# Retention stage with scores copied out by ScalarE, decay applied on the way out of PSUM, halved key sums and batched head roots

### Which function is being tuned?

```python
Dmat = gammas[:, None, None] ** jnp.abs(n[:, None] - n[None, :])
Q = _xpos(jnp.einsum('bsd,hde->bhse', X, W_Q), False)
K = _xpos(jnp.einsum('bsd,hde->bhse', X, W_K), True)
V = jnp.einsum('bsd,hde->bhse', X, W_V)
scores = jnp.einsum('bhse,bhte->bhst', Q, K)
p = jax.nn.softmax(scores, axis=-1) * Dmat[None]
Y = jnp.einsum('bhst,bhte->bhse', p, V)
Yg = jnp.moveaxis(Y, 1, 2).reshape(-1, H, DH)
mu = Yg.mean(axis=-1, keepdims=True)
var = Yg.var(axis=-1, keepdims=True)
Yn = ((Yg - mu) * jax.lax.rsqrt(var + 1e-05)).reshape(-1, H * DH)
Yn = (Yn * gn_weight + gn_bias).reshape(b, s, H * DH)
G = X @ W_G
return G * jax.nn.sigmoid(G) * Yn @ W_O
```

### What was edited?

The retention is rewritten, its mathematics rearranged but kept. ScalarE copies the scores from PSUM to a ring of three tiles in SBUF, and VectorE reads them there. TensorE turns the exponentials directly, and VectorE multiplies by the decay while it takes them out of PSUM. The sum over the keys is halved three times on GpSimd, with a last sum of nine on VectorE. The mean over each head is taken out of V's weights, and the division by the key sum is gone: the head norm does not change when Y is scaled, so the sum's square times epsilon is added to the variance instead. The 11 steps of the inverse root run on VectorE once for four groups. The layer norm's mean is taken out of the weights, and its scale is in a diagonal matrix with which `turn_x` multiplies. The class token's keys are gathered for four images into one transpose, one product with `own` and one set of mixing matmuls. Y is in two PSUM buffers, and ScalarE copies it out and squares it. GpSimd applies the head norm and the gate. All ticks are written out, a group spans up to 11 of them, and the last groups' output alternates between two pairs of PSUM banks. Unchanged steps, declarations and the changed indices of single lines are left out of the diff here.

```diff
+    PART, PARTS = 16, 3
+    YB, SW, SR = 6, 10, 3
...
+        sc = [m.sb(f"t_sc{i}", [S, 2, HP, S]) for i in range(SR)]
+        ex = [m.sb(f"t_ex{i}", [S, G, HP, 2 * S]) for i in range(2)]
+        p_cls = [m.sb(f"t_pcls{i}", [S, G, 32]) for i in range(2)]
+        half, quarter = m.sb("t_half", [S, G * NH, 32]), m.sb("t_quarter", [S, G * NH, 16])
+        p_s, p_t = m.ps("t_ps", [S, 2, 512]), m.ps("t_pt", [128, 512])
+        p_y = [m.ps(f"t_py{i}", [S, G * NH, DH]) for i in range(2)]
+        turned_p = p_t[:, 0:(HP + 1) * S].rearrange("p (a b) -> p a b", b=S)
+        cls_values = p_t[:, (HP + 1) * S:(HP + 1) * S + D]
...
+        LAST, TAIL = 10, NG - 6
+        def turned_into(g):
+            return pm1 if g > TAIL and g % 2 else pm0
+        def out_into(g):
+            return pm2 if g > TAIL and g % 2 else pm0
+        def early(g):
+            return g if g < TAIL else -1
+        def late(g):
+            return g if g >= TAIL else -1
...
+                def scaled_identity(p):
+                    wait(dve, s["x_turned"], (p - PARTS + 1) * NB)
+                    nc.vector.tensor_tensor(diag[p % PARTS][:], bc(ident_cls[:], 1, PART), bc(st["rstd"][:, p * PART:(p + 1) * PART], 2, C),
+                                            ALU.mult).then_inc(s["diag_made"], 1)
...
-                def norm(g, p, j2):
...
+                def shift(g, j):
+                    n = g * G + j
+                    q = n % 2
+                    dve.wait_ge(s["scores_kept"], n + 1)
+                    nc.vector.tensor_reduce(neg[q][:], sc[n % SR][:], X, ALU.max, negate=True).then_inc(s["maxed"], 1)
+                    dve.wait_ge(s["maxed"], n + 1)
+                    wait(dve, s["exped"], n - 1)
+                    nc.vector.tensor_tensor(lg[q][:], sc[n % SR][:], bc(neg[q][:], 3, S), ALU.add).then_inc(s["shifted"], 1)
...
+                def fade(g, j):
+                    n = g * G + j
+                    dve.wait_ge(s["p_turned"], n + 1)
+                    wait(dve, s["mixed"], n - 1)
+                    last = nc.vector.tensor_tensor(pt[n % 2][:], turned_p[:, 0:HP, :], decay[:], ALU.mult)
+                    if j == G - 1:
+                        last = nc.vector.tensor_tensor(pt_cls[:], bc(turned_p[:, HP, :], 1, G), decay_cls[:], ALU.mult)
+                    last.then_inc(s["pt_kept"], 1)
+                def keep_v_cls(g):
+                    wait(dve, s["mixed"], (g - 1) * G)
+                    nc.vector.tensor_tensor(v_cls[g % 2][:], cls_values, own[:], ALU.mult).then_inc(s["v_cls_ready"], 1)
+                def variance(g):
+                    wait(dve, s["root_steps"], ROOT * (g // NB - 1))
+                    dve.wait_ge(s["summed"], g + 1)
+                    nc.vector.tensor_reduce(tot[:], part[g % 2][:], X, ALU.add).then_inc(s["totalled"], 1)
+                    dve.wait_ge(s["squared"], g + 1)
+                    nc.vector.tensor_reduce(ss[:], sq[:], X, ALU.add).then_inc(s["squares_added"], 1)
+                    dve.wait_ge(s["totalled"], 3 * g + 1)
+                    nc.vector.tensor_tensor(tot_sq[:], tot[:], tot[:], ALU.mult).then_inc(s["totalled"], 1)
+                    dve.wait_ge(s["totalled"], 3 * g + 2)
+                    nc.vector.tensor_tensor(tot_sq[:], tot_sq[:], eps[:], ALU.mult).then_inc(s["totalled"], 1)
+                    dve.wait_ge(s["squares_added"], g + 1)
+                    dve.wait_ge(s["totalled"], 3 * g + 3)
+                    nc.vector.tensor_tensor(ve[g // NB % 2][:, g % NB, :], ss[:], tot_sq[:], ALU.add).then_inc(s["ve_ready"], 1)
+                def head_roots(q):
+                    dve.wait_ge(s["ve_ready"], (q + 1) * NB)
+                    wait(dve, s["yh_ready"], (q - 1) * NB)
+                    inverse_root(nc, dve, rs[q % 2][:].rearrange("p a b -> p (a b)"), ve[q % 2][:].rearrange("p a b -> p (a b)"), root[:],
+                                 s["root_steps"], q * ROOT)
...
-                def total(j):
-                def divide(g, p, j2):
-                def center(g, p, j2):
-                def head_norm(g, p, j2):
...
-                ticks(dve, NG, [
-                    (3, shift(0)), (4, total(3)), (2, rotate_q), (5, center),
-                    (3, shift(1)), (3, total(0)), (2, rotate_k), (5, variance), (7, statistics),
-                    (3, shift(2)), (6, affine), (3, total(1)), (0, norm),
-                    (3, shift(3)), (6, add), (2, keep_v_cls), (2, gate), (3, total(2)), (5, head_norm), (4, divide)])
...
+                for t in range(NG + LAST + 1):
+                    if t % NB == 0 and t // NB + 1 < B // PART:
+                        scaled_identity(t // NB + 1)
+                    run(shift, t - 2, 0)
+                    run(rotate_q, t - 1)
+                    run(fade, t - 3, 1)
+                    run(variance, t - 4)
+                    if t % NB == NB - 1 and 4 <= t < NG + 4:
+                        head_roots(t // NB - 1)
+                    run(shift, t - 2, 1)
+                    run(rotate_k, t - 1)
+                    run(fade, t - 3, 2)
+                    run(shift, t - 2, 2)
+                    run(statistics, early(t - 9))
+                    run(fade, t - 3, 3)
+                    run(shift, t - 2, 3)
+                    run(add, early(t - 8))
+                    run(add, late(t - 9))
+                    run(statistics, late(t - 10))
+                    run(fade, t - 2, 0)
+                    run(keep_v_cls, t - 2)
+                    run(gate, t - 1)
...
+                def head_norm(g):
+                    pool.wait_ge(s["root_steps"], (g // NB + 1) * ROOT)
+                    wait(pool, s["y_turned"], g - 1)
+                    nc.gpsimd.tensor_tensor(yh[g % 2][:], y[g % YB][:], bc(rs[g // NB % 2][:, g % NB, :], 2, DH), ALU.mult).then_inc(s["yh_ready"], 1)
+                def total(g):
+                    e = ex[g % 2][:].rearrange("p a i c -> p (a i) c")
+                    pool.wait_ge(s["exped"], (g + 1) * G)
+                    wait(pool, s["p_turned"], (g - 1) * G)
+                    ends = e[:, :, 0::2 * S - 1].rearrange("p (j i) a -> p j i a", i=HP)
+                    nc.gpsimd.tensor_copy(p_cls[g % 2][:, :, 0:NH].rearrange("p j (i a) -> p j i a", a=2), ends).then_inc(s["cls_gathered"], 1)
+                    keys = e[:, :, 1:2 * S - 1].rearrange("p i (a k) -> p i a k", a=2)
+                    nc.gpsimd.tensor_tensor(half[:].rearrange("p (i a) k -> p i a k", a=2), keys[:, :, :, 0:32], keys[:, :, :, 32:NP], ALU.add).then_inc(s["halved"], 1)
+                def total_rest(g):
+                    r = part[g % 2]
+                    wait(pool, s["totalled"], 3 * g - 3)
+                    pool.wait_ge(s["cls_gathered"], g + 1)
+                    nc.gpsimd.tensor_copy(r[:, :, 8].rearrange("p (j h) -> p j h", h=NH), p_cls[g % 2][:, :, 0:NH])
+                    pool.wait_ge(s["halved"], 2 * g + 1)
+                    nc.gpsimd.tensor_tensor(quarter[:], half[:, :, 0:16], half[:, :, 16:32], ALU.add).then_inc(s["halved"], 1)
+                    pool.wait_ge(s["halved"], 2 * g + 2)
+                    nc.gpsimd.tensor_tensor(r[:, :, 0:8], quarter[:, :, 0:8], quarter[:, :, 8:16], ALU.add).then_inc(s["summed"], 1)
...
-                def fade(j):
-                def power(part):
...
+                def gated(g):
+                    pool.wait_ge(s["u1_ready"], g + 1)
+                    wait(pool, s["out_made"], g - 1)
+                    nc.gpsimd.tensor_tensor(u[g % 2][:], u1[g % 2][:], swish[:, g % SW, :], ALU.mult).then_inc(s["u_ready"], 1)
+                for t in range(NG + LAST):
+                    run(head_norm, t - 8)
+                    run(add_q, t - 1)
+                    run(total, t - 3)
+                    run(gated, t - 8)
+                    run(add_k, t - 1)
+                    run(total_rest, t - 3)
...
+                def square(g):
+                    act.wait_ge(s["mixed"], g * G + G)
+                    wait(act, s["squares_added"], g)
+                    nc.scalar.activation(sq[:], p_y[g % 2][:], ACT.Square, scale=DH ** -0.5).then_inc(s["squared"], 1)
+                def keep_y(g):
+                    wait(act, s["yh_ready"], g - YB + 1)
+                    nc.scalar.copy(y[g % YB][:], p_y[g % 2][:]).then_inc(s["y_kept"], 1)
+                def keep_scores(g, j):
+                    n = g * G + j
+                    act.wait_ge(s["scored"], n + 1)
+                    wait(act, s["shifted"], n - SR + 1)
+                    nc.scalar.copy(sc[n % SR][:], scores).then_inc(s["scores_kept"], 1)
+                def exponent(g, j):
+                    n = g * G + j
+                    act.wait_ge(s["shifted"], n + 1)
+                    wait(act, s["summed"], g - 1)
+                    wait(act, s["p_turned"], (g - 1) * G)
+                    nc.scalar.activation(ex[g % 2][:, j].rearrange("p (a b) (c k) -> p a (b c) k", a=2, c=2), lg[n % 2][:], ACT.Exp).then_inc(s["exped"], 1)
...
```

(221 more changed lines are left out.)

221 lines of the change are left out of this document (65 added, 156 removed).

### Where does the old version spend its time?

One profiled execution on the slowest core, in us unless ns is written; L12 is line 12 of the kernel. 1 busy time (PEld: TensorE's weight loads), 2 busy tenths in 40 slices (PEclk: granted clock), 3 DMA queues, 4 the chain that ended last, 5 costly groups with the idle time before them and its releaser, 6 DMA issues. The chain is left out here.

```text
span 1796.1 us, 29904 instructions
## 1 busy us (share of the span) xinstructions
PE 1600.8 (89%) x9750; PEld 1219.2 (68%) x9750; DVE 1413.2 (79%) x2605; ACT 994.6 (55%) x2094; POOL 848.8 (47%) x764
## 2 busy tenths in 40 slices
PE   6999978885989968998998989999587999999999
PEld 5777757774984745665665656665486877777777
DVE  6888868884763777999999999997544788788786
ACT  6766635552224425555555555554132887788786
POOL 0000001113860016677777777776530776667675
PEclk9999989996559979998999989997585999999999
DMA  9988910001440000000000000000100544444542
GB/s 353 342 328 334 341 55 1 1 2 51 112 103 24 1 17 1 1 1 0 0 0 0 0 0 0 0 0 1 41 9 15 125 97 94 98 98 95 105 97 49
DMA packets 68772, 134.47 MB, mean 75 GB/s; under 512 B 26594, under 2 KB 39411, under 8 KB 62396
## 3 DMA queue, kind: packets, MB, share of 16 engines
q1 hardware_dynamic: 68668, 133.15, 25.1%
HBM read 124.31 MB, written 8.82 MB: 74 GB/s over the span
## 5 line engine op out<-in xcount | busy, mean ns | idle before, releaser
L1514 POOL TENSOR_TENSOR n_hsp<-n_hs,n_hsp 128x512 fp32r<-128x512 f32 (+1 forms) x204 | 277.2, 1362 | 174.6 <-ACT n_hsp L1577 168.7
L1533 DVE TENSOR_TENSOR n_hs<-n_ph,n_gate 128x512 f32<-128x512 f32 (+1 forms) x272 | 175.8, 660 | 84.3 <-ACT n_ph L1571 77.6
L1597 PE MATMUL n_ph<-n_xs,n_w 128*128 128x512 f32 (+1 forms) x816 | 231.8, 393 | 5.7 <-DMA n_b<-in_b2m 4.5
L1597 PE MATMUL n_py<-n_hsp,n_w 128*128 128x512 f32 (+1 forms) x816 | 226.8, 387 | 0.7 <-POOL n_hsp L1514 0.6
L1571 ACT ACTIVATE n_ph<-n_ph,n_b 128x512 f32<-128x512 f32 (+1 forms) x272 | 174.6, 642 | 53.0 <-PE n_ph L1597 52.4
L1046 POOL TENSOR_TENSOR t_pd<-t_ex,decay 65x512 f32<-65x512 f32 x128 | 191.1, 1493 | 24.0 <-ACT t_ex L1103 24.0
L412 POOL TENSOR_TENSOR a_pr<-a_ex,a_inv 65x260 f32<-65x260 f32 x32 | 19.7, 616 | 386.3 <-DVE a_inv L395 386.3
L1057 POOL TENSOR_TENSOR t_rs<-t_ve,minus_half 65x16 f32<-65x16 f32 x64 | 187.6, 2932 | 21.0 <-DVE t_ve L996 20.6
L145 DVE TENSOR_TENSOR tok_xl<-tok_x,tok_xh 128x2560 fp32r<-128x2560 f32 (+2 forms) x80 | 171.6, 2178 | 23.6 <-ACT tok_xh L139 23.6
L1597 PEld LDWEIGHTS n_ph<-n_xs,n_w 128*128 128x128 f32 x816 | 149.4, 191 | 46.9 <-DVE n_hs L1533 13.4
L1577 ACT CAST n_hsp<-n_hs 128x512 fp32r<-128x512 f32 (+1 forms) x272 | 162.0, 596 | 24.4 <-DVE n_hs L1533 22.6
(11 more groups left out here) (219 smaller groups left out, 3526.8 us busy)
## 6 DMA issues: line engine op xcount, KB each, us to landing
tok_x<-in_patches SPq DMA_DIRECT2D x48, 1280.0 KB, 6.2
n_gate<-gates_by_expert SPq DMA_DIRECT2D x60, 512.0 KB, 4.8
tok_x<-in_patches SPq DMA_DIRECT2D x16, 768.0 KB, 5.2
weighted_rows<-r_woh SPq DMA_DIRECT2D x16, 260.0 KB, 3.5
selt<-weighted_rows SPq DMA_DIRECT2D x16, 260.0 KB, 3.2
out<-n_ho SPq DMA_DIRECT2D x32, 130.0 KB
n_gate<-gates_by_expert SPq DMA_DIRECT2D x8, 320.0 KB, 5.0
r_idxb<-chosen_rows SPq DMA_DIRECT2D x16, 130.0 KB
```

The costliest lines, as they stand in the source:

```text
L1514: nc.gpsimd.tensor_tensor(hsp[n % HB][1][:, c], hs[n % HS][:, c], hsp[n % HB][0][:, c], ALU.subtract).then_inc(low_by_pool, 1)
L1533: nc.vector.tensor_tensor(hs[n % HS][:, c], p_h[n % 4][:, c], gate[e // 2][:, e % 2, c], ALU.mult).then_inc(scaled, 1)
L1597: ins = nc.tensor.matmul(out, w[i], x[j], start=first and i + j == 0, stop=last and i == 1)
```

### What were the times without the change?

| what | value |
| --- | --- |
| time before, median of 3 | 1802.93 us (1796.79 to 1813.34) |
| profiled execution, time | 1797.92 us |
| its span | 1796.1 us |
| busy share of the span: TensorE, VectorE, ScalarE, GpSimd | 89%, 79%, 55%, 47% |
| first to last exponential of the retention | 673.3 to 1263.4 us |
| mean granted TensorE clock, 800 to 1000 us | 0.94 of full speed |

### What did the forecast say?

TensorE was taken as the bound at 16.3 us a group: 2.2 us saved in each of 32 groups, 70 us, less about 6 us for pipeline and setup, gives 64 us saved and 1739 us, range 1700 to 1770.

### Did it help?

New time over old: 1.144, so slower.

The changed kernel takes 2063.64 us (median of 4 runs), the kernel before 1800.66 us on the same chip (median of 4, the three of 1802.93 us and one more): ratio 1.144, 95% interval 1.138 to 1.150. It is 263 us slower.

The account below looks back on a forecast made before the run.

Parts of the forecast that it names:

- The step that failed: Middle of the retention: TensorE loses its waits, and its 16.8 us of work a group become the new bound.
- the wait for the shifted scores: TensorE's wait in each group for VectorE's shift, forecast as replaced by a wait for ScalarE's score copy.
- The rival: ScalarE's in-order copy, wait for shift, exponential, next copy stretches a group to 19.5 us: 1840 us; slower-side chance 0.06.
- 12.5 us of work a group: VectorE in the retention: about 17.2 us a group, loses about 8.7 us, gains about 4 us.
- 12 to 13 us: ScalarE's work a group after trading its PSUM copies of P for four score copies and two of Y.
- GpSimd's halving sums: Key sums moved to GpSimd, estimated at 10 us a group; it loses two powers of 2.9 us and the decay.
- The deeper pipeline and the setup: Added cost of a deeper pipeline and of setting up centred weights, about 6 us, taken off the 70 us saved.
- 16.3 us of TensorE work: TensorE's expected time a group in the retention, below 16.8 us because some of that was stretched by waiting.
- three small transposes: TensorE's only forecast saving of work in each group; it otherwise keeps almost all its work.

### Why was the prediction wrong?

The forecast was 1739 us, 3.5% faster; measured were 2063.6 us, 14.4% slower.

**The main cause.** ScalarE was put between the scores and everything that needs them, in a queue that stands still. Its copy of V into a buffer of two tiles waits for the last mixing matmuls near the end of TensorE's tick, and the rewrite put half of K's masking and the copy of the fourth image's scores behind it. VectorE's shift (the subtraction of the row maximum) waits for that score copy, its addition to `h` stands behind the shift, and TensorE's turn of the next input x needs the PSUM bank that the addition reads. So TensorE stood 5.9 us a group before that turn where it had stood 1.0. With a third V buffer and nothing else the kernel took 1888.1 us: 175.5 of the 263 us. With the scores read from PSUM again, and nothing else undone, it took 1894.0 us, and with both 1839.0 us. With the addition moved ahead of the shift it took 1947.6 us, and the wait moved to the next scores.

**The second cause.** GpSimd's first halving of the keys holds up VectorE's square of the key sum, which lasts 2.18 us a group where its shortest was 0.17, ahead of K's rotation, and TensorE waits 3.0 us a group before V. With the first halving cut from 1024 to 64 elements a row the kernel took 1969.8 us, 93.9 us less; on top of the third buffer and the scores read from PSUM the same cut took 1839.0 to 1757.3 us. The cut does not free the path wholly: the square and the product with epsilon behind it fell from 2.8 us together to about 1.0, for the next GpSimd operation, of 0.74 us, holds up one or the other. The Trainium skill, page "SBUF — State Buffer", section "Who interferes with whom", says that a VectorE instruction with two SBUF inputs contends with a GpSimd instruction that reads SBUF. The trace agrees: the square beside the halving of 2.40 us ends 0.04 us after it, and the subtraction of the maximum takes 916 ns on average from SBUF and 696 ns from PSUM.

**The step that failed** was that TensorE loses its waits and its 16.8 us of work a group become the new bound. It compared busy sums: after the change no engine was to have more work in a group than TensorE, so TensorE's sum was taken for the period. That holds only if no ring of waits through the queues is longer. The period became 26.8 us with TensorE busy for 18.4 of them (136.96 / 200 x 26.8). I had put the wait for the shifted scores down as replaced by one for ScalarE's copy, and priced that at nothing, without asking what stands ahead of that copy in ScalarE's queue and what that waits for.

**The rival was near in kind, too small and on another path.** It was ScalarE's serial chain of copy, shift and exponential, at 19.5 us a group and 1840 us, with a chance of 6%. The chain that was measured does not run from image to image but through the wait at the copy of V, the addition and the bank that the turn of x shares with it.

**The clock followed the waits.** TensorE's granted clock fell to 0.73 over the stretch, and the turn of x took 1.94 us after its wait. With matmuls filling that wait the turn's own took 275 ns each for 421 ns, the clock over the stretch was 0.82, and the whole gained only 29 us. The clock behind the other wait stayed low in that run, so 29 us is what was measured and not a bound on the clock's share.

**The prices.** VectorE was to have 12.5 us of work a group and had 15.2 us, blocked time included; with the halving cut, the third buffer and scores read from PSUM it had 12.9 us (151.28 / 200 x 17.1). ScalarE was priced at 12 to 13 us and measured 11.1 us. GpSimd's halving sums, estimated at 10 us, took 4.7 us (2.39 + 1.27 + 1.06): their length in itself was no matter, their place beside VectorE's products was. The deeper pipeline and the setup were priced at 6 us, and the tower outside the stretch grew by about 7.

**With the three obstacles taken away** (third V buffer, scores read from PSUM, first halving cut short) the kernel took 1757.3 us, inside the range of 1700 to 1770 us, but part of that is luck. The forecast had 16.3 us of TensorE work a group and no waits. Measured were 14.4 us of work (168.37 / 200 x 17.1) and 2.6 us of waits for the shift (30.4 / 200 x 17.1). The work was mis-sized mostly because the forecast took the class token's saving for three small transposes: its matmuls went from 4.2 us a group ((18.4 + 16.9 + 9.5) / 200 x 18.6) to 1.6 ((11.7 + 4.7 + 2.6) / 200 x 17.1). The two errors nearly cancel. That run also leaves out most of the key sum: it shows where the loss lay, not a finished kernel.

Left open: how the 306 us between the changed kernel and that run divide. The third buffer saves 175.5 us alone. Reading the scores from PSUM saves 170 alone, another 49 after the buffer, or 72 after buffer and cut (1829.0 to 1757.3). The cut saves 59 to 94 us by what else is undone. They overlap, and no single split is right. Reading from PSUM also makes the subtraction shorter and takes four copies a group off ScalarE, and no run parts these from the place of the copies in the queue; the third buffer and the moved addition are the runs that change the queue's waits alone.

### What carries over to other kernels?

Before work is moved to an engine with time to spare, write down what stands ahead of it in that engine's queue and what each of those steps waits for: the new step inherits all of it, and so does everyone who waits for it. When no engine is full in the profile after, follow the longest wait of the engine that used to be full, line by line, to the first step that waited for work at the end of that engine's own tick; one more buffer there is a cheap test, and took 175.5 us off here. Keep small VectorE operations with both inputs in SBUF off a chain that others wait for while a long GpSimd operation runs. And when a sum of prices comes true, check its terms: here the work was too high and the waits too low.

### What did the runs show of the hardware?

- A VectorE product of 65x32 from SBUF lasted 2.18 us beside a GpSimd addition of 65x1024 and 0.17 us at its shortest; with that addition cut to 65x64 it lasted 0.18 us, or 0.85 us where the next GpSimd operation, of 0.74 us, ran beside it. VectorE's reductions (670 to 681 ns in all 32 groups) and its products that read PSUM (400 to 429 ns in all 128) kept their times. The delay counts as busy time, not as a wait.
- After a wait of 5.9 us TensorE's matmuls of 65x66 took 421 ns each, at a granted clock of 0.50 (909 to 911 us), the lower level of 1.2 GHz. Where the wait had been filled with matmuls they took 275 ns, at 0.98 (875.4 to 876.5 us of that run).
- A wait of 2.0 us on a semaphore that ScalarE's masking raised is listed as "issue" in the waits' view; only the timeline shows the mask's end beside the start of the scores.
